# A two-layer decoder: the lead, the order of the first turn and norms, the late gathers and six key jobs of the second layer are moved

**Profile.** How to read it: one execution, slowest core, us unless ns; L and a number is a source line. 1 busy time by engine, 2 the same in 40 slices (tenths; PEclk the granted TensorE clock), 3 DMA queues, 4 the chain that set the end, 5 groups by cost and what they waited for, 6 DMA issues and landing times.

```text
span 590.9 us, 10548 instructions
## 1 busy us (share of the span) xinstructions
PE 494.7 (84%) x3348; PEld 356.7 (60%) x3348; DVE 301.0 (51%) x873; ACT 289.6 (49%) x947; POOL 207.5 (35%) x384
## 2 busy tenths in 40 slices
PE   3989879899999999798985748787887878689993
PEld 3864554677777676644845636665665556456662
DVE  0233333656656676230317547655565634477882
ACT  1455455667667753335253437665556554223330
POOL 2000010333333443250044035555456555543543
PEclk9799999999999999879997558967868768879997
DMA  8900000000000000011511200000000000000000
GB/s 313 378 3 2 1 1 1 2 2 2 2 1 1 2 2 1 1 36 44 166 45 37 94 0 2 2 0 1 3 0 1 1 2 1 0 1 10 9 6 11
DMA packets 12210, 17.55 MB, mean 30 GB/s; under 512 B 897, under 2 KB 9729, under 8 KB 11777
## 3 DMA queue, kind: packets, MB, share of 16 engines
q1 hardware_dynamic: 11650, 15.89, 7.8%
q0 software_dynamic: 512, 1.05, 0.6%
HBM read 14.58 MB, written 2.36 MB: 29 GB/s over the span
## 4 chain that ended last, share of the span: by engine, by line
PE 58%; DVE 13%; ACT 10%; issue 9%; POOL 7%; DMA 1%; DVEq 0%; POOLq 0%; SPq 0%; ACTq 0%
PE bank L455 49%; PE bank L525 6%; ACT probs L819 5%; ACT k_a L865 2%; DVE negmax L958 2%; POOL rstd L1328 1%; DMA attn_sb<-attn 1%; POOL z L1341 1%; PE bank L639 1%; ACT mixt_x L834 1%; POOL ve L1327 1%; POOL r L1338 1%; DVE r_sum L1255 1%; POOL z L1400 1%; PE bank L614 0%
## 5 line engine op out<-in xcount | busy, mean ns | idle before, releaser
L819 ACT ACTIVATE probs<-bank,negmax 128x128 f32<-128x128 f32 (+2 forms) x512 | 136.6, 360 | 72.1 <-DVE negmax L958 72.0
L958 DVE TENSOR_REDUCE negmax<-bank 128x4 f32<-128x512 f32 (+2 forms) x128 | 73.4, 580 | 60.7 <-PE bank L455 60.4
L1365 POOL TENSOR_TENSOR probs<-probs,xinv 128x308 f32<-128x308 f32 (+1 forms) x64 | 44.9, 705 | 109.7 <-DVE xinv L974 109.7
L525 PE MATMUL bank<-const_sb,probs 128*128 128x128 f32 (+2 forms) x384 | 65.2, 296 | 12.0 <-POOL probs L1365 11.2
L455 PE MATMUL bank<-xt_a,attn_sb 128*128 128x128 f32 x384 | 63.0, 323 | 8.6 <-DMA attn_sb<-attn 4.0
L455 PEld LDWEIGHTS bank<-xt_a,attn_sb 128*128 128x128 f32 x384 | 59.1, 236 | 12.4 <-issue 5.0
L525 PEld LDWEIGHTS bank<-const_sb,probs 128*128 128x128 f32 (+2 forms) x384 | 44.2, 142 | 32.7 <-POOL probs L1365 13.9
L826 ACT COPY probs_t<-bank 128x512 f32<-128x512 f32 (+1 forms) x64 | 37.8, 590 | 45.0 <-PE bank L525 44.9
L455 PE MATMUL bank<-g_x,xt_x 128*128 128x308 f32 (+1 forms) x128 | 53.5, 504 | 1.6 <-ACT xt_x L856 1.3
L455 PE MATMUL bank<-ctx_all,ffn_sb 128*128 128x308 f32 x128 | 44.4, 466 | 6.8 <-ACT k_a L865 2.1
L455 PE MATMUL bank<-probs_t,v_x 77*64 77x128 f32 (+1 forms) x512 | 45.4, 302 | 5.3 <-ACT probs_t L826 2.3
(11 more groups left out here) (184 smaller groups left out, 740.7 us busy)
## 6 DMA issues: line engine op xcount, KB each, us to landing
cross_sb<-cross SPq DMA_DIRECT2D x2, 2113.5 KB, 14.2
w_sb<-w SPq DMA_DIRECT2D x16, 256.0 KB, 5.2
ffn_sb<-ffn SPq DMA_DIRECT2D x1, 1672.0 KB, 6.8
attn_sb<-attn SPq DMA_DIRECT2D x2, 512.0 KB, 6.7
attn_sb<-attn SPq DMA_DIRECT2D x1, 772.0 KB, 17.6
slots_dram<-hidden SPq DMA_DIRECT2D x1, 640.0 KB, 18.2
outs_dram<-slot_out SPq DMA_DIRECT2D x2, 320.0 KB, 4.0
out<-cur_x SPq DMA_DIRECT2D x8, 64.0 KB, 1.5
```

What stands on the lines that cost most here:

```text
L525: last = nc.tensor.transpose(banks[u.turn % len(banks)][0:keys, i * P:(i + 1) * P], probs[:, u.ring, i, 0:keys], ident)
L819: last = nc.scalar.activation(probs[:, u.ring, i, 0:keys], scores[:, i, :], ACT.Exp, bias=negmax[:, u.ring, i:i + 1])
L958: nc.vector.tensor_reduce(negmax[:, u.ring, :], scores_of(layer, u), axis=AX_X, op=ALU.max, negate=True)\
L1365: gp.tensor_tensor(part, part, xinv[:, u.ring, :].unsqueeze(2).to_broadcast([P, GROUP, keys_of(layer, u)]), ALU.mult)\
```

**Timings so far.**

| what | us |
|---|---|
| median of 3 runs | 587.25 |
| profiled execution | 592.66 |
| its span in the trace | 590.9 |
| TensorE busy in the span | 494.7 (84%) |
| VectorE busy | 301.0 (51%) |
| ScalarE busy | 289.6 (49%) |
| GpSimd busy | 207.5 (35%) |

**Task.**

```python
# layer 0
x = _layernorm(x + attn0(x))            # 16 heads, 8 + 32 dims of a head
x = _layernorm(x + xattn0(x, ctx))
# experts of layer 0: top 1 of 8, at most cap tokens of each expert
idx = jnp.argmax(probs, axis=-1); pos = ...cumsum...; kept = pos < cap
disp = zeros.at[idx * cap + pos].add(t * kept)
eout = relu(disp @ W1) @ W2
x = _layernorm(x + where(kept, eout[flat], t) * factor)
# layer 1
q, k, v = split(x @ w_in.T + b_in)
att = softmax(einsum('blhd,bmhd->blmh', q, k) * scale, axis=2)
opt = einsum('blmh,blhd->blhd', att, v)     # a token's own value times its weights' sum
x = _layernorm(x + opt @ w_out.T + b_out)
n = stable_layernorm(x, g_in)
k, v = split(ctx @ Wkv), a null key and value ahead of them   # 78 keys
o = softmax((n @ Wq) k^T * scale) v @ Wo
x = _layernorm(x + stable_layernorm(o, g_out))
x = _layernorm(x + moe(x))               # top 2 of 16 experts, and a shared one
```

**Change tried.** In the second layer twelve "a" units lead, not ten. Six of the sixteen key jobs leave the list that runs before the layer (`WHILE_STORED`) and go one each to the start slot and slots 0 to 4. The output turn, output product, norm and stable norm of batch 0 are put in earlier slots (`out = last + 2`, with one slot less to `after_a` and to the statistics); for the other batches `out` is `last + 5`, and `last` itself is two slots earlier. In their slots `ta`, `ya` and `xa` of batch 0 and `xa` of batch 1 come first. The sum of the second gather group moves ahead of the layer's first slot, the third group's gathers are issued one slot later, after the second group's `rstd`, and that group's sum and norm come one slot later on VectorE.

```diff
--- before.py
+++ after.py
@@ -113,7 +113,7 @@
     return sorted(range(HEADS), key=lambda h: place_of(layer, h))
 
 
-LEAD = (12, 10)
+LEAD = (12, 12)
 
 
 def unit_slots(layer):
@@ -187,6 +187,10 @@
         table.setdefault(slot, []).append(what)
 
     free = -1
+    if layer:
+
+        for slot, name in enumerate(KEYS[1][10:], -1):
+            put(jobs, slot, name, 1)
     for k in range(BATCHES):
         first, last = slot_of(layer, "a", k, 0), slot_of(layer, "a", k, 3)
         at = (lambda early: -1) if k == 0 else (lambda early: first - early)
@@ -211,12 +215,12 @@
             put(jobs, at(3), "ka0", k)
             free = at(1)
             put(jobs, free, "va", k)
-            out = last + 3
+            out = last + (5 if k else 2)
             put(jobs, out, "ta", k)
             put(jobs, out + 1, "ya", k)
-            put(pool, out + 2, "after_a", k)
-            put(stats, out + (3 if k < BATCHES - 1 else 2), "sa", k)
-            put(pool, out + (4 if k < BATCHES - 1 else 2), "norm_a", k)
+            put(pool, out + (2 if k else 1), "after_a", k)
+            put(stats, out + (3 if 0 < k < BATCHES - 1 else 2), "sa", k)
+            put(pool, out + (4 if 0 < k < BATCHES - 1 else 2), "norm_a", k)
         put(jobs, min(out + 5, slot_of(layer, "x", k, 0) - 1), "xx", k)
         end = slot_of(layer, "x", k, 3) + VALUE_LAG + 1
         put(jobs, end, "yx", k)
@@ -265,7 +269,7 @@
 LEFT = context_plan(PLANS[0][0])
 WHILE_NORM = [n for n, _ in LEFT[:6]]
 WHILE_SENT = ["nk"] + [n for n, _ in LEFT[6:]] + VALUES
-WHILE_STORED = KEYS[1]
+WHILE_STORED = KEYS[1][:10]
 
 JOBS, EMPTIED = [], {"s": 0, "v": 0}
 
@@ -290,6 +294,10 @@
         slot.pool += pool.get(at, ())
     return [start, *slots]
 
+
+
+for _row in PLANS[1][0].values():
+    _row.sort(key=lambda what: what not in (("ta", 0), ("ya", 0), ("xa", 0), ("xa", 1)))
 
 ALL_SLOTS = [lay_slots(0)]
 NORM_JOBS = [new_job(name, 1, 1, "s") for name in WHILE_NORM]
@@ -1069,6 +1077,8 @@
             nb = LAYERS[layer]["blocks"]
             nc.vector.tensor_scalar(kb_scaled[:, 0:nb], wa(layer, "bk"), LAYERS[layer]["scale"], None, ALU.mult)\
                 .then_inc(ready_kb, 1)
+            if layer:
+                dve_sum_group(dve, 1)
             for slot in ALL_SLOTS[layer]:
                 if slot.scored:
                     dve_unit_max(dve, layer, s, slot.scored)
@@ -1086,11 +1096,10 @@
                 for name, k in slot.stats:
                     dve_stat(dve, s, name, k)
                 if layer and slot is ALL_SLOTS[1][0]:
-                    dve_sum_group(dve, 1)
                     dve_norm_group(dve, 1)
-                elif layer and slot is ALL_SLOTS[1][1]:
+                elif layer and slot is ALL_SLOTS[1][2]:
                     dve_sum_group(dve, 2)
-                elif layer and slot is ALL_SLOTS[1][2]:
+                elif layer and slot is ALL_SLOTS[1][3]:
                     dve_norm_group(dve, 2)
 
         CHAIN = 17
@@ -1430,9 +1439,9 @@
                         gp_norm_x(gp, layer, s, k)
 
                 if layer and slot is ALL_SLOTS[1][0]:
-                    gp_get_group(gp, 2)
                     gp_rstd_group(gp, 1)
                 elif layer and slot is ALL_SLOTS[1][1]:
+                    gp_get_group(gp, 2)
                     gp_rstd_group(gp, 2)
             if layer:
                 gp_ffn_take(gp, 1)
```

**Outcome.** Slower: a run takes 0.64% more time than it did.

The change makes the kernel slower: 590.69 us median (587.48 to 594.47, 39 runs) against 587.44 us (583.42 to 593.34, 39 runs), a ratio of 1.0064 with a 95% interval of 1.0048 to 1.0081. The forecast was 581 us.

The account below looks back on a forecast made before the run. No one engine's work bounds the second layer's opening; TensorE waits in turn for gathered rows, maxima and norms. 587.25 - 6 (hole) - 0.5 (start), steady stretch at no gain, rounded to 581 us, range 575.5 to 586.5.

Parts of the forecast that it names:

- The hole of 7.60 us ahead of the first cross-attention unit: Second layer's opening: TensorE's wait for batch 0's stable norm, its largest single hole, was to fall to 1 or 2 us.
- The opening: Second layer's start: batch 1's turn some 4 us earlier, later gathers holding VectorE; net 0 to 1 us gained.
- The smaller hole: TensorE's shortened wait before the first cross-attention unit, filled by two more self-attention units, gives back about 6 us.
- The steady stretch: Second layer's later batches: cross-attention's closing jobs meet other projections; no gain, uncertainty 3 us.
- The forecast's way to a slower result: Closing jobs, projections and norms cost over 1 us in each alternating batch, late gathers 2 us; near 589 us, chance 0.07.

**Why the prediction was wrong.**

**What holds the time.** The main cause of the slowdown is the order of work on GpSimd. Two more leading self-attention units put the closing of cross-attention batches 0 to 4 two slots later (its output product, statistics and norms), and so its norms run in one in-order queue right ahead of the norms and scalings that TensorE needs next. With that delay put alone into the kernel before, for one of these five batches, the kernel took 597.77 us beside 587.93 (medians; ratio 1.0173, interval 1.0127 to 1.0219). With only the order of two norms swapped on GpSimd, the changed kernel took 585.20 us and not 590.69, a ratio to the kernel before of 0.9932 (0.9898 to 0.9965).

**The hole of 7.60 us ahead of the first cross-attention unit was to fall to 1 or 2 us.** Right in direction, wrong in size. That wait did go to zero, but a new one of 4.59 us for the rows of self-attention batch 3 appeared ahead of it, as GpSimd takes that batch only behind batch 0's norm. The cross-attention began at the same time in the trace (349.09 and 349.14 us), with two more units done.

**The opening was to net 0 to 1 us, since the late gathers hold VectorE.** Near. Once the traces are set to the same start, the third maximum came 0.3 us earlier, where 0.7 was forecast. The turn of batch 1 came 2.2 us earlier, where some 4 us was forecast, because a wait of 2.79 us had moved to the turn of batch 0. With the lead and the output turns of the later batches set back and the rest of the change kept, batch 0's earlier norm among it, the kernel took 586.16 us beside 588.71, ratio 0.9973 (0.9941 to 1.0004): anything from a gain of 3.5 us to a loss of 0.2. How much of it comes from the gathers and how much from batch 0's norm was not timed apart.

**The smaller hole was to give back about 6 us, since the two units that fill it come out of the alternating stretch.** The gain was there on the way: at the turn of batch 5 the trace after was 8.5 us ahead of the trace before. At the turn of batch 6 it was 6.1 us ahead, with 28 matmuls put off behind that turn, and at the turn of batch 7 only 0.3. TensorE's wait for the stable norm of the last batch had gone from 2.63 to 6.47 us.

**The steady stretch was put at no gain, with an uncertainty of 3 us for the closing jobs.** This is the step that failed. The cost of the cross-attention's closing was priced at zero in the sum, where it was to meet other projections. In its place the runs showed a loss as large as the whole gain that was forecast: twelve leading units with the later output turns, and nothing else changed, took 595.66 us beside 588.71, ratio 1.0106 (1.0060 to 1.0152), a loss of 6 to 7 us although the hole had shrunk to 2.05 us. The cost was the order of norms on GpSimd. The forecast's way to a slower result, at 589 us and with a chance of 0.07, did name norms and over 1 us in each of five alternating batches. That part came near: TensorE's waits for the stable norm were 1.05, 1.05, 2.40, 2.04 and 6.47 us at batches 3 to 7, where only the last had waited. By the traces the loss fell in the last two batches; that it did so because most slots there hold no self-attention unit to fill the time is likely, but was not tested. GpSimd was busy for only 35% of the span, which says little of this: its chain ahead of the last turn lasts 13.6 us, of which about 10 us is work, in 21 instructions, and the rest waits on its own last result and on VectorE's.

**Why more room for the last batch didn't help.** With the output turn and norms of the last self-attention batch two slots earlier the changed kernel took 595.08 us, and with them three slots earlier 590.17, beside its 590.69. Both removed the wait for the norm and brought one of 9.39 or 4.12 us for scaled weights, since those scalings stand behind the norms in the same queue. The Trainium skill, "TensorE: Matmul & The Clock Gate", Part 2 (What happens when you issue a matmul), says that TensorE is the only engine that reorders, and that only its weight loads are pulled ahead. The trace agrees for GpSimd: in the first of the two kernels no weights were scaled for 13.7 us while norms ran.

**What stays open.** The norms' order is shown as the cause by adding and by removing it. By what path it takes the time is shown only in part. From the first key job to the final mixture of experts TensorE is idle for 49.7 us in the kernel before, 49.2 with the lead alone and 50.1 with the one closing later, while its busy time for the same matmuls grows from 161.0 to 166.4 and 165.2 us, at a mean granted clock of 0.77, 0.73 and 0.75. Over whole executions the median granted clock is 0.886 before, 0.881 in the changed kernel, 0.885 with the swap, and 0.880 and about 0.872 in those two slower kernels. So part of the loss is TensorE working at a lower clock, and how much of it follows from the waits was not separated. Nor was it separated how much of the changed kernel's loss lies at the last batch and how much in batches 3 to 6: the swap of norms acted on batches 3 to 7 together. The delay of one closing cost more (9.8 us) than the lead alone (7.0 us), though the lead delays that closing and four more, and no run says why. The traces also show smaller costs than the medians (for the swap 2.0 us up to the last turn, against 5.5 us), and each kernel has one trace, while executions of one kernel differ by up to 10 us.

**What to carry to other kernels.**

When units of work are shifted in a software pipeline, list for every in-order queue what each slot now holds, the lightly used engines too: a chain of small dependent operations that runs two slots later moves everything queued behind it. Look hardest at the slots whose filling work has ended; here a lead of 8.5 us went in the last two batches. An early deadline is not met by issuing its work sooner if that work then stands in front of other work in the same queue; swap the member of the chain whose result nobody needs yet. And compare TensorE's busy time and granted clock for the same matmuls, not its waits alone, before a loss is put down to waiting.

**What the runs showed of the hardware.**

The same 320 matmuls of the final mixture of experts take 78.4 to 82.8 us in the eight traces, each of another kernel, though nothing in this stage was changed. Two rows from its first turn to the end, first of the changed kernel, then of the kernel with the change's opening but not its lead. The columns are start:end, length, then busy us (and instructions) of TensorE, its weight loads, VectorE, ScalarE and GpSimd, then granted clock, DMA share, GB/s:

```profile
510.18:592.20 82.02, 69.02 (x320) 45.63 (x320) 56.09 (x206) 22.21 (x64) 35.61 (x57) 0.90 0.02 7
```

```profile
501.41:579.80 78.39, 65.65 (x320) 42.82 (x320) 56.63 (x206) 22.18 (x64) 35.38 (x57) 0.93 0.03 7
```

The granted clock differs, 0.90 and 0.93, and TensorE's busy time with it, by 3.4 us. This is as large as the effect of the change (3.25 us by medians), so one trace of each kernel could not have settled it. The Trainium skill, "TensorE: Matmul & The Clock Gate", Part 1 (The HAM clock gate), says that how many matmuls a kernel runs at the lower clock before the clock rises varies from run to run. The runs agree in that the mean granted clock of the changed kernel's executions lay between 0.874 and 0.890.
